# A new static order for attention: projections in quarters, one score step per key block, query projections moved ahead

## The diff under test

`reckon()` gets a new model: every projection is four pieces of two matmuls (both half forms go); scores and probabilities times values are one step per key block (h = 0, 1) and no longer per unit; the next score step goes first when it is ready, and other work is only begun if it ends at most SLACK = 400 ns after that step's time; the assumed durations are new. Queries are no longer projected from the key tiles but from `xq`, a copy of the own tokens that the host lays out by group, with a rope table of its own (`qtab`) and a statistics order that takes the own blocks first; all four groups' queries stand before tiles 4 to 15 in the order of fills. The output weight shares the query weight's buffer, and is loaded after the last query projection. The code can also split a head pair's keys in passes with stored partial sums (`PL`, `PS`, `AD`); with the `PASSES` given, none is split and these steps don't occur.

```diff
+NXQ = 1
+NVA = 8
+SLACK = 400
+GROUPS = [range(4, 8), range(8, 12), range(12, 16)]
+PASSES = [(0, 0, 2), (1, 0, 4), (2, 0, 6), (3, 0, 8)]
+QORDER = [0, 1, 2, 3]
+CHAINS = [(i_, p_, j0_, j1_) for i_, j0_, j1_ in PASSES for p_ in range(NPAIR)]
-OPENING = [("WL", 0, 0), ("XL", 0), ("WL", 1, 0), ("XL", 1), ("WL", 0, 1), ("XL", 2), ("WL", 1, 1), ("XL", 3),
-           ("WL", 2, 0), ("LL",), ("WL", 2, 1), ("WO",)]
+OPENING = [("WL", 0, 0), ("XL", 0), ("WL", 2, 0), ("XQ", 0), ("WL", 1, 0), ("XL", 1), ("XL", 2), ("XL", 3), ("WL", 0, 1), ("WL", 2, 1),
+           ("LL",), ("WL", 1, 1)]
+STATS = [4 * t for t in range(4)] + [m for m in range(16) if m % 4] + [4 * t for i_ in QORDER[1:] for t in range(4 * i_, 4 * i_ + 4)] + [m for m in range(16, 64) if m % 4]
...
+    rq(0)
+    rb(0), rb(1)
+    kq(0, 0)
+    qq(0, 0)
+    vv(0, 0)
...
+    for i in QORDER[1:]:
+        rq(i)
+        for g in range(4):
+            qq(i, g)
+    for ts in GROUPS:
+        tiles(ts)
...
-        put(("S", u), "PE", len(HALVES[u]) * n * 0.42, *cost)
...
+            previous = ("S", u, h)
+            put(previous, "PE", n / 2.4 + 5, *cost)
...
-            put(("A", u), "PE", 4 * (n // 128) * 42, *after)
...
+                put(("A", u, h), "PE", (2 * (n // 128) + (8 if final and h else 0)) * 29.8, *after)
...
+    put(("WO",), "POOL", 900, *[(done("QP", i, 3, 1), 200) for i in range(4)])
...
+                    if turn <= now:
+                        best = (0, nxt)
+                    else:
+                        room = turn + SLACK - now
+                        for x in ready[e]:
+                            if x[0] == "S":
+                                continue
...
+                            if job[x][1] + (96 if mode == "S" else 0) > room and x[0] not in ("N",):
+                                continue
+                            if best is None or rank[x] < best[0]:
+                                best = (rank[x], x)
...
-    wo_sb = sb("wo_sb", [128, NCH, DM], BF16)
+    wo_sb = wx_sb
+    xq_sb = sb("xq_sb", [128, NCH, TT], BF16)
...
-                    for n in range(4):
-                        if kind == "QP" and n >= 2 or kind == "QP+" and n < 2:
-                            continue
-                        for kc in range(NCH):
-                            m = pe.matmul(fbank(first)[:, 128 * n:128 * (n + 1)], wq_sb[:, kc, 256 * gq + 128 * s:256 * gq + 128 * (s + 1)],
-                                          xb[:, n, kc, 0:128], start=kc == 0, stop=kc == 7)
+                        pe.wait_ge(S["ld_xq"], 16 * (QORDER.index(i) + 1))
+                    for kc in chunk:
+                        m = pe.matmul(fbank(x), wq_sb[:, kc, 256 * gq + 128 * s:256 * gq + 128 * (s + 1)], xq_sb[:, kc, :],
+                                      start=kc == 0, stop=kc == 7)
```

More of the change, by code:

```diff
@@ L44 @@
 NPIECE = 24 * NEXP
-UNITS = []
[L49 to L54, removed]
+PASSES = [(0, 0, 2), (1, 0, 4), (2, 0, 6), (3, 0, 8)]
+QORDER = [0, 1, 2, 3]
+CHAINS = [(i_, p_, j0_, j1_) for i_, j0_, j1_ in PASSES for p_ in range(NPAIR)]
+FIRST = [c[2] == 0 for c in CHAINS]
+FINAL = [c[3] == 2 * c[0] + 2 for c in CHAINS]
+CHAIN_OF = {c[:2]: n for n, c in enumerate(CHAINS) if FINAL[n]}
+FINAL_OF = {n: 8 * c[0] + c[1] for n, c in enumerate(CHAINS) if FINAL[n]}
+assert sorted(FINAL_OF.values()) == list(FINAL_OF.values())
+UNITS = []
+for c_, (i_, p_, j0_, j1_) in enumerate(CHAINS):
+    for k_ in range(4 * j0_, 4 * j1_):
+        if FINAL[c_] and p_ % 4 == 0 and k_ == 4 * j1_ - 1:
+            UNITS.append(("lat", c_, 0))
+        UNITS.append(("key", c_, 2 * k_))
 HALVES = [(0,) if x[0] == "lat" else (0, 1) for x in UNITS]
@@ L84, in put, with done @@
         job[item] = (engine, ns, after)
-    frees = {}
+    evict = {}
+    MM = 220
     def fill(kind, key, ns, evac, evac_engine, evac_ns, *after, more=()):
[L91 to L99, removed]
+        name = (kind, *key)
+        count = piece_count(name)
+        for n in range(count):
+            put((*name, n), "PE", ns / count, *(after if n == 0 else [((*name, n - 1), 0)]))
+        put(evac, evac_engine, evac_ns, ((*name, count - 1), 230), *more)
+        evict[name] = evac
+    def done(kind, *key):
+        name = (kind, *key)
+        return (*name, piece_count(name) - 1)
     land = 3000
@@ L140, in vv @@
+        put(("QS", i, g), "POOL", 1500, (("QE", i, g, 1), 100))
     def vv(a, hf):
         for tb in range(4):
[L142 to L148, removed]
+            engine, ns = ("ACT", 580) if a < NVA else ("DVE", 800)
+            fill("VP", (a, tb, hf), 8 * MM, ("VE", a, tb, hf), engine, ns,
+                 (("load", "XL", a), 2000), (("CE", 1, hf), 150), (("RS", a), 0), (("RSQ", a // 4), 0))
@@ L162, in reckon @@
                 kq(a, g)
-            qq(i, g)
         for a in ts:
@@ L167, in reckon, with latents @@
             kq(a, 3)
-        qq(i, 3)
-    for s, (i, p, j) in enumerate(SEGS):
+    def latents():
+        fill("LK", (), 300, ("LKE",), "DVE", 200, (("load", "LL"), 2000))
+        for hf in range(2):
+            fill("LV", (hf,), 900, ("LVE", hf), "DVE", 900, (("load", "LL"), 2000))
+    rq(0)
[3 more added lines that the diff above has]
+    vv(0, 0)
+    kq(1, 0)
+    vv(1, 0)
+    rb(2), rb(3)
+    for a in (2, 3):
+        kq(a, 0)
+        vv(a, 0)
+    for a in range(4):
+        kq(a, 1)
+    qq(0, 1)
+    latents()
+    for a in range(4):
+        kq(a, 2)
+    qq(0, 2)
+    for a in range(4):
+        vv(a, 1)
+    for a in range(4):
+        kq(a, 3)
+    qq(0, 3)
+    for i in QORDER[1:]:
[4 more added lines that the diff above has]
+        tiles(ts)
+    for s, (c, j) in enumerate(SEGS):
+        p = CHAINS[c][1]
         old = []
         if s >= NKV:
-            io, po, jo = SEGS[s - NKV]
-            old = [(("A", NUMBER["key", io, po, 8 * jo + 6]), 0)]
+            co, jo = SEGS[s - NKV]
+            old = [(("A", NUMBER["key", co, 8 * jo + 6], 1), 200)]
         need = [(("KS", 2 * j + n, p // 2), 5000) for n in range(2)]
@@ L178, in reckon @@
         put(("load", "SL", s), "DMA", 2300, (("SL", s), 500))
-    for P in range(NTILE * NPAIR):
-        i, p = divmod(P, NPAIR)
+    for c, (i, p, j0, j1) in enumerate(CHAINS):
         old = []
[L182 to L187, removed]
-        n = TT - first_col(u)
[L189 to L194, removed]
-        for h in HALVES[u]:
[L196 to L199, removed]
-        put(("S", u), "PE", len(HALVES[u]) * n * 0.42, *cost)
-        for h in HALVES[u]:
+        if c >= NQS:
+            old = [(("S", last_unit(c - NQS), 1), 200)]
+        put(("QL", c), "SP", 60, (("QS", i, p // 2), 6000), *old)
+        if c in PARTN:
+            n = PARTN[c]
+            old = []
+            if n >= NPT:
+                co = PARTS[n - NPT]
+                old = [(("AD", co), 100)] if FINAL[co] else [(("PS", co), 5000)]
+            if not FIRST[c]:
+                put(("PL", c), "SP", 60, (("PS", PART_BEFORE[c]), 5000), *old)
+            if not FINAL[c]:
+                put(("PS", c), "SP", 60, (("AC", c), 100))
@@ new lines, in reckon @@
+    slot = [None, None]
+    previous = None
+    for u, (kind, c, kb) in enumerate(UNITS):
+        i, p, j0, j1 = CHAINS[c]
+        n = TT - first_col(u)
+        for h in HALVES[u]:
+            cost = [(("QL", x), land) for x in (range(c, c + 4) if kind == "lat" else [c])]
+            if kind == "key":
+                cost.append((("load", "SL", seg_of(u)), 3000))
+            else:
+                cost.append((("LKE",), 150))
+            if slot[h] is not None:
+                cost.append((slot[h], 338))
+            if previous:
+                cost.append((previous, 0))
+            previous = ("S", u, h)
+            put(previous, "PE", n / 2.4 + 5, *cost)
@@ L202, in reckon @@
             more = []
             if kind == "key" and KEYN[u] >= NPB:
-                more = [(("A", KEYU[KEYN[u] - NPB]), 100)]
-            put(("E", u, h), "ACT", ns + (100 if kind == "key" and (kb + h) // 4 < NRAW else 0), (("S", u), -1 if HALVES[u] == (0, 1) and h == 0 else 120), *more)
-            before[h] = ("E", u, h)
+                more = [(("A", KEYU[KEYN[u] - NPB], h), 220)]
+            raw = 93 if kind == "key" and (kb + h) // 4 < NRAW else 0
+            put(("E", u, h), "ACT", n * 1.667 + 59 + raw, (previous, 213), *more)
@@ L207, in reckon @@
+            slot[h] = ("E", u, h)
             if kind == "key" and kb >= 16 * i:
-                put(("M", u, h), "DVE", 250, (("E", u, h), 120))
+                put(("M", u, h), "DVE", 340, (("E", u, h), 290))
         if kind == "key":
[L210 to L215, removed]
@@ new lines, in reckon @@
+            for h in (0, 1):
+                after = [(("M", u, h), 200) if kb >= 16 * i else (("E", u, h), 338)]
+                if h == 1:
+                    after.append((("A", u, 0), 0))
+                elif KEYN[u]:
+                    after.append((("A", KEYU[KEYN[u] - 1], 1), 0))
```

(166 more changed lines are left out.)

523 lines of the change are left out of this document (263 added, 260 removed), and 2 rows, old and new, of the table SEMS.

## The program it belongs to

```python
# attention: 16 heads of 64, rope on q and k, 8 latent keys/values seen by every query
xn = layernorm(x)
q, k, v = rope(xn @ Wq), rope(xn @ Wk), xn @ Wv
k_full, v_full = concat([k, lk]), concat([v, lv])
# position t sees real keys up to the end of its 16-token page, and all latents
attn = softmax(where(mask, q @ k_full.T / 8, -inf))
x = x + (attn @ v_full) @ W_out
# experts: top 2 of 8, each u*sigmoid(u)*v of width 2048
xn = layernorm(x)
weights = softmax(top2(xn @ Wg))
x = x + sum_e weights[e] * ((silu(xn @ W1[e]) * (xn @ W2[e])) @ W3[e])
```

## The kernel as it stood

| what | us |
|---|---|
| measured, median of 3 runs | 2551.76 (2548.72 to 2668.24) |
| profiled execution, slowest core (3), span | 2542.6 |
| spans of the eight cores | 2506.9 to 2542.6 |
| TensorE (PE) busy | 2115.9 (83%) |
| ScalarE (ACT) busy | 1567.1 (62%) |
| VectorE (DVE) busy | 1144.6 (45%) |
| exponentials of key blocks, ACT | 820.4 + 262.8 |

### Profiler output for the unedited kernel

The page is one execution under the profiler, slowest core; times in us unless marked ns, Lnnn a source line. Parts: engine busy times, 40 slices in busy tenths (PEclk is TensorE's granted clock), DMA queues, the critical chain, the costliest instruction groups (busy, mean ns, idle before and its releaser), DMA issues. The chain is left out here.

```text
span 2542.6 us, 66148 instructions; the slowest of 8 cores (2506.9 to 2542.6 us)
## 1 busy us (share of the span) xinstructions
PE 2115.9 (83%) x28296; PEld 1446.1 (57%) x28304; DVE 1144.6 (45%) x2058; ACT 1567.1 (62%) x1942; POOL 364.6 (14%) x522
## 2 busy tenths in 40 slices
PE   3588586998998999999877777739899999999970
PEld 1234343544454454555444444429799999999970
DVE  4557567624455353444301110256355446445536
ACT  0015461886885878888799999605455565555540
POOL 2211112111012010110300000041311111111105
PEclk9799899999999999999999999959899999999995
DMA  9957867437344363334452222148798888888879
GB/s 166 191 151 230 200 179 226 113 116 161 97 133 132 106 150 115 106 106 145 123 146 78 77 76 77 51 129 133 148 149 143 143 148 146 142 143 145 136 238 314
DMA packets 151185, 362.65 MB, mean 143 GB/s; under 512 B 32496, under 2 KB 47216, under 8 KB 148720
## 3 DMA queue, kind: packets, MB, share of 16 engines
q0 software_dynamic: 72128, 189.57, 38.6%
q1 hardware_dynamic: 78768, 168.86, 22.0%
HBM read 412.66 MB, written 71.57 MB: 190 GB/s over the span
## 5 line engine op out<-in xcount | busy, mean ns | idle before, releaser
L1090 ACT ACTIVATE prob<-ps 128x1024 bf16<-128x1024 f32 (+3 forms) x1024 | 820.4, 921 | 108.6 <-PE ps L898 93.9
L898 PE MATMUL ps<-qsl,kseg 64*128 64x512 bf16 (+3 forms) x2560 | 414.7, 356 | 105.4 <-ACT prob L1090 88.5
L1414 DVE TENSOR_TENSOR hid<-hid,ps 128x1024 bf16<-128x1024 bf16 x256 | 312.6, 1221 | 319.2 <-ACT hid L1112 319.2
L1112 ACT ACTIVATE hid<-ps 128x1024 bf16<-128x1024 f32 x256 | 262.2, 1024 | 274.0 <-PE ps L1019 274.0
L918 PEld LDWEIGHTS ps<-vseg,prob 128*128 128x128 bf16 x8704 | 307.2, 98 | 151.3 <-issue 117.8
L918 PE MATMUL ps<-vseg,prob 128*128 128x65 bf16 x8704 | 374.8, 195 | 7.7 <-issue 4.9
L1223 DVE TENSOR_TENSOR prob<-prob,mask_sb 128x256 bf16<-128x256 bf16 x512 | 138.8, 287 | 459.2 <-ACT prob L1090 453.4
L898 PEld LDWEIGHTS ps<-qsl,kseg 64*128 64x128 bf16 x2560 | 115.6, 93 | 362.5 <-ACT prob L1090 179.6
L1090 ACT ACTIVATE prob<-ps,rate 128x1024 bf16<-128x1024 f32 (+1 forms) x256 | 262.8, 1086 | 83.4 <-PE ps L898 73.5
L845 PE MATMUL ps<-xb,wk_sb 128*128 128x512 bf16 x1024 | 261.2, 392 | 41.4 <-DVE rot_sb L1206 17.2
L1013 PE MATMUL ps<-xtm,ring 128*128 128x0 bf16 x4096 | 275.1, 221 | 23.2 <-DVE xtm L1396 13.2
(11 more groups left out here) (159 smaller groups left out, 1429.0 us busy)
## 6 DMA issues: line engine op xcount, KB each, us to landing
ring<-wuvy POOLq DMA_DIRECT2D x192, 512.0 KB, 6.3
vseg<-v_scr SPq DMA_DIRECT2D x160, 260.0 KB, 3.7
kseg<-k_scr SPq DMA_DIRECT2D x160, 256.0 KB, 3.2
xs<-xr SPq DMA_DIRECT2D x64, 512.0 KB, 6.1
v_scr<-vsb POOLq DMA_DIRECT2D x32, 520.0 KB, 4.8
xb<-xt POOLq DMA_DIRECT2D x16, 1024.0 KB, 22.4
k_scr<-rot_sb POOLq DMA_DIRECT2D x128, 128.0 KB
x<-xr SPq DMA_DIRECT2D x16, 512.0 KB, 4.5
```

What stands on the lines that cost most here:

```text
L898: m = pe.matmul(pS[h][:, hd, cols(u)], kseg[64 * hd:64 * (hd + 1), s % NKV, k0:k0 + 128], qsl[64 * hd:64 * (hd + 1), P % NQS, cols(u)])
L1090: a.activation(out, pS[h][:, :, cols(u)], AF.Exp, scale=scale).then_inc(S["a_exp"], 1)
L1112: a.activation(hid[:, c, h, :, :], ps[2 * (v % 2)][:, :, :], AF.Silu).then_inc(S["a_si"], 1)
L1414: v.tensor_tensor(part, part, ps[2 * (u % 2) + 1][:, :, :], ALU.mult).then_inc(S["d_h"], 1)
```

## On the chip

The kernel now needs 1.4% more time.

The changed kernel takes 2579.84 us (median, 2579.32 to 2581.21), the kernel before 2550.24 us beside it. The ratio is 1.0137 with a 95% interval of 1.0117 to 1.0157: 30 us slower, where 35 us faster was forecast. Some executions of any kernel here run slowed by a few per cent on part of the cores; all ratios and intervals leave them out, while the medians hold every run. The profiled execution has a span of 2579.4 us on core 2 (before: 2542.6 us on core 3).

A forecast was written before the change was run, and what follows sets the result against it. TensorE was taken to bound attention until about 1,350 us, ScalarE its last 200 us. Savings of 30 + 15 + 15 less 25 for alternation made 35 us, 2,517 us; predicted 2,515 us, range 2,460 to 2,565 us.

The forecast's parts named there:

- Who sets the pace: Attention with its projections, first 1,550 us: TensorE sets the pace until about 1,350 us, ScalarE in the last 200 us.
- The matrix work stays: TensorE's matmuls in attention and projections: work unchanged; wide query projection saves next to nothing, 65.3 us for 65.6.
- The price of the alternation: TensorE, first three groups: up to 768 extra switches, 0.05 to 0.07 us more at perhaps half, giving back 25 us.
- the sum: Whole kernel: 30 + 15 + 15 - 25 = 35 us less, 2,517 us.
- The forecast's 15 us for such waits: 450 to 1,350 us: single score steps remove perhaps 15 of the 26.1 us that scores waited for exponentials.
- The 30 us from waits for query slices: TensorE's waits of 23.1, 3.0 and 6.4 us for late query slices: projecting queries well ahead takes away 30 us.
- The opening, 15 us: Transfer-limited start up to 130 us: one load less before first scores, output weight leaves it, about 15 us saved.
- The strongest way to the other side: TensorE-bound part: every split costs a full switch, an estimated 77 us, and waits return elsewhere, 2,575 us; no own chance given.
- the 60 us of savings: Attention stage: the forecast's savings of 30 us query-slice waits, 15 us waits for exponentials and 15 us opening.

## Review

### Why the prediction was wrong

The main cause of the slower kernel is the finer alternation on TensorE between scores, which use 64 of its rows, and everything else, which uses 128. Splitting nothing but these steps in the kernel before, with order, loads and queries kept, made it 1.61% slower (interval 1.41 to 1.81%), as much as the whole change (1.37%, interval 1.17 to 1.57%). A second cause lies behind it and shows only when the first is gone: with all queries projected before key tiles 4 to 7, TensorE stands idle between 450 and 600 us and ScalarE gets its scores late.

1. **Who sets the pace: right in the main.** TensorE was taken to bound the kernel up to about 1,350 us and ScalarE after. In the kernel before ScalarE took over at 1,260 us already (busy 87.90 of the next 90 us, TensorE 68.29), and in the changed kernel TensorE is busy 84.91 there: it keeps the pace longer. There TensorE is busy 99.83 of 100 us from 1,100 to 1,200 us, and ScalarE 197.06 of 200 us from 1,350 to 1,550 us.

2. **"The matrix work stays": right for the matmuls, and not enough.** The wide query projection was to save nothing, and took 68.6 us for 65.6. But TensorE's busy time rose from 2115.9 to 2190.9 us with fewer matmuls, since busy time holds what each change of step costs: splitting the steps of the kernel before, with the same matmuls, raised it to 2168.1.

3. **The price of the alternation: this step failed by its size.** The forecast put 0.05 to 0.07 us on half of 768 switches, 25 us. The price was read from one pair's duration against a mean over all shapes, and both hold overlap. Start-to-start times give 0.10 us at each change between the 64-row and 128-row steps, in both directions. There are 1,116 more of them, 743 of these before 1,350 us, so the count of 768 was nearly right and the halving was not: 743 at 0.10 us are an estimated 74 us, for the 25 of the sum. A cycle of two key blocks and four projection matmuls takes 2.20 us after and 2.10 before. Without the waits for exponentials inside the older score step it would take 2.00 there, so the changes cost 0.20 and the waits they remove return 0.10. The forecast's 15 us for such waits came (from 450 to 1,350 us scores wait 10.1 us for exponentials instead of 26.1, and more inside the steps), but the return is half as large as what pays for it. The kernel before with its steps split has the same cycle, 2.21 us.

4. **The 30 us from waits for query slices: this step failed by its mechanism.** TensorE stood 23.1 us from 298 to 321 us before the second latent step of group 0. The forecast took it away with the queries that are now projected well ahead, and those are the later groups'. But the wait is for group 0's own last queries, which stand last in both kernels: the changed kernel stands at the same step 18.4 us, until 328 us. Of the 32.5 us of such waits (23.1, 3.0 and 6.4) only 14.1 went: the two before steps of later groups, at 444 and 624 us, and 4.7 us of this one. A wait on a loaded slice names the buffer, not which of its uses; the start time of the step told it, and was not looked up.

5. **The opening, 15 us: it came, and was lost again.** The first exponential starts at 142 us instead of 213. By 300 us both kernels have done 78 of them, for the reason in point 4.

6. **What was not in the sum: the early queries' other side.** The 192 wide query matmuls of groups 1 to 3 go before the keys and values of tiles 4 to 7, without which group 1 has no work. By 600 us 242 exponentials are done instead of 269, and ScalarE is busy 80.47 us of 150 between 450 and 600 us instead of 124.44. TensorE loses there too: it is busy 128.76 us instead of 143.69, with two waits of 7.59 and 8.21 us for VectorE's rotation of keys and queries, and its granted clock is 0.91 instead of 1.00. The order costs 0.7% once alternation is undone: with both blocks in one step and projections in pieces of four matmuls again the kernel is at 1.0096 of before with the early queries (1.0069 to 1.0124), and at 1.0023 with those of groups 2 and 3 behind tiles 4 to 7 (1.0007 to 1.0040). In the second kernel 300 exponentials are done by 600 us, but by 900 us the two are level (505 and 502). What the better order keeps is TensorE's time, 141.26 us busy from 450 to 600 us for 119.37; that this is the path by which the 0.7% come is argued from these numbers, and not shown by a run.

The two causes do not add. Undoing only the alternation, with projections still in pieces of two matmuls (quarters), gave TensorE its time back (2121.1 us busy) and left the kernel at 1.0138 of before; undoing only the order of the queries gave 279 exponentials by 600 us and left it at 1.0123. Two engines that can each hold the end would look like this. It is not shown to be so, because each of these edits also let the model write a new order with new waits of its own, such as one of 15.7 us in the kernel with the later queries; only the split of the kernel before kept its order. With both undone, and projections in pieces of four (halves), it is 0.23% above before (0.07 to 0.40%), so the own query load, the opening and the new durations of the model together bring nothing that was measured. How much of the rest belongs to quarters is open: with early queries and both blocks in one step, quarters have 1.0138 (1.0113 to 1.0163) and halves 1.0096 (1.0069 to 1.0124). The one run that made halves of quarters with single steps, with the slack raised from 400 to 900 ns, was slower (1.0200), and its cause was not found.

The strongest way to the other side was named in the forecast as exactly this, a full price for every split, with 2,575 us; its price of 0.1 us was right, and it was held too unlikely: the range ended at 2,565 us and the kernel took 2579.84 us. That its time lies so close is in part luck: 77 us on the 2551.76 us of before make 2,569 us if the 60 us of savings come and 2,629 us if none does, and the second cause was not in it.

### What to carry to other kernels

Where two engines alternate, count the changes of row tiling in the fixed order and price them by start-to-start times of steps of two lengths (the price is what does not scale), before cutting steps finer; a wait that finer steps remove must exceed it, and here it was half of it. When a unit of work is moved ahead, ask what stands behind it and who is fed by that, and follow the feeding by a count of finished items at fixed times, to the end of the stage: here a lead at 600 us was gone at 900. And if undoing one suspect does nothing, undo it together with the next before clearing it: here undoing either alone left the time within 0.15% of where it was, and undoing both, with the larger pieces, took nearly all of it back.

### What was not expected of the hardware

A change between 64-row and 128-row matmuls costs 0.10 us each way, though values to projection, both of 128 rows, costs nothing visible (0.25 us for eight matmuls and 0.50 for sixteen). Four times wider matmuls for the queries (512 columns for 128) were not faster: 256 took 68.6 us, where 1,024 narrow ones had taken 65.6 us; start to start the medians are 216 ns for a wide one and 56 ns for a narrow one, and four of these make 224. Right after TensorE had stood idle 7.59 us, sixteen projection matmuls took 6.47 us instead of 3.63. TensorE's busy time, which is modelled from pipelined matmuls, rose by 75 us with 740 fewer matmuls; the Trainium skill, Perfetto Trace Analysis, section Identifying the Most-Contended Engine, warns that matmul busy time is no good measure of the distance to the roofline, and the trace agrees: it grew here while the matrix work stayed.
